# Attention kernel on 8 cores: a new split of chunk 0's passes (8, 8 and 16 tiles), with GpSimd taking every second low half in two of them

**Profile.** One profiled execution on the slowest core, in us unless ns is written; L12 is line 12 of the kernel. 1 busy time (PEld: TensorE's weight loads), 2 busy tenths in 40 slices (PEclk: granted clock), 3 DMA queues, 4 the chain that ended last, 5 costly groups with the idle time before them and its releaser, 6 DMA issues.

```text
span 429.0 us, 10638 instructions; the slowest of 8 cores (427.5 to 429.0 us)
## 1 busy us (share of the span) xinstructions
PE 413.8 (96%) x3368; PEld 273.4 (64%) x3368; DVE 367.5 (86%) x625; ACT 318.6 (74%) x619; POOL 64.1 (15%) x69
## 2 busy tenths in 40 slices
PE   7998898999999999999999999999999999999996
PEld 6654455656666666666666666666667666666664
DVE  5969869999888998899989998899999998966655
ACT  4956786678877777767777677777777777778893
POOL 5524744141411010000000010001000100000000
PEclk9999989999999999999999999999999999999998
DMA  7701000000000010002000110001000200010201
GB/s 184 252 12 46 3 2 1 2 2 3 2 2 0 21 57 2 2 2 73 3 2 2 38 38 2 3 21 55 2 2 2 75 2 1 2 46 32 74 2 38
DMA packets 9732, 11.87 MB, mean 28 GB/s; under 512 B 3646, under 2 KB 4752, under 8 KB 9680
## 3 DMA queue, kind: packets, MB, share of 16 engines
q1 hardware_dynamic: 9492, 11.01, 9.2%
q10 hardware_dynamic: 188, 0.19, 0.2%
HBM read 7.81 MB, written 3.15 MB: 26 GB/s over the span
## 4 chain that ended last, share of the span: by engine, by line
PE 87%; DVE 5%; issue 3%; ACT 2%; DMA 1%; POOL 0%; SPq 0%; DVEq 0%; ACTq 0%; POOLq 0%
PE acc_bank L668 29%; PE m_bank L540 13%; PE s_bank L643 12%; PE s_bank L630 12%; PE s_bank L631 12%; DVE part_max L982 3%; DMA x_stage<-x_parts 1%; PE y_bank L718 1%; PE y_bank L716 1%; PE y_bank L717 1%; PE y_bank L704 1%; DVE p_lo L1096 1%; PE y_bank L601 1%; ACT p_hi L881 1%; PE acc_bank L561 0%
## 5 line engine op out<-in xcount | busy, mean ns | idle before, releaser
L881 ACT ACTIVATE p_hi<-s_bank 128x512 f16<-128x512 f32 x255 | 151.5, 594 | 88.7 <-PE s_bank L643 88.5
L1096 DVE TENSOR_TENSOR p_lo<-s_bank,p_hi 128x512 f16<-128x512 f32 x247 | 169.3, 685 | 38.1 <-ACT s_bank L889 36.1
L982 DVE TENSOR_REDUCE part_max<-m_bank 128x1 f32<-128x512 f32 x256 | 172.3, 680 | 8.7 <-PE m_bank L540 8.2
L889 ACT ACTIVATE s_bank<-s_bank 128x512 f32<-128x512 f32 x247 | 147.4, 597 | 0.0
L668 PE MATMUL acc_bank<-v_ops,p_hi 128*128 128x193 f16 x1024 | 147.0, 246 | 0.2
L668 PE MATMUL acc_bank<-v_ops,p_lo 128*128 128x97 f16 x1024 | 141.0, 207 | 0.2 <-DVE p_lo L1096 0.2
L668 PEld LDWEIGHTS acc_bank<-v_ops,p_hi 128*128 128x128 f16 x1024 | 100.1, 98 | 14.6 <-issue 1.2
L668 PEld LDWEIGHTS acc_bank<-v_ops,p_lo 128*128 128x128 f16 x1024 | 98.9, 97 | 16.2 <-issue 4.9
L540 PE MATMUL m_bank<-q_hi,k_hi 96*128 96x512 f16 x256 | 97.7, 382 | 7.5 <-DVE part_max L982 6.4
L643 PE MATMUL s_bank<-k_hi,q_hi 98*128 98x512 f16 x255 | 97.4, 382 | 0.0
L630 PE MATMUL s_bank<-k_lo,q_hi 96*128 96x512 f16 x255 | 97.0, 380 | 0.1
(11 more groups left out here) (167 smaller groups left out, 270.4 us busy)
## 6 DMA issues: line engine op xcount, KB each, us to landing
x_stage<-x_parts SPq DMA_DIRECT2D x16, 256.0 KB, 7.3
y_sb<-x SPq DMA_DIRECT2D x8, 384.0 KB, 3.6
y<-y_sb SPq DMA_DIRECT2D x14, 192.0 KB, 2.1
y<-y_sb SPq DMA_DIRECT2D x4, 96.0 KB, 1.9
k_hi<-max_rows SPq DMA_DIRECT2D x20, 1.0 KB, 2.0
k_hi<-k_hi SPq DMA_DIRECT2D x2, 96.0 KB, 2.1
w_in<-w_parts ACTq DMA_DIRECT2D x1, 144.0 KB, 3.1
w_in<-w_parts SPq DMA_DIRECT2D x1, 144.0 KB, 3.3
```

What stands on the lines that cost most here:

```text
L881: nc.scalar.activation(p_hi[:, g % P_RING, :], s, ACT.Exp, bias=P_SHIFT, scale=exp_scale)
L889: nc.scalar.activation(full, s, ACT.Exp, bias=P_SHIFT, scale=exp_scale).then_inc(p_done, 1)
L982: nc.vector.tensor_reduce(part_max[:, kt, qb:qb + 1], m_bank[number % M_RING][:, :], axis=AX.X, op=ALU.max).then_inc(max_taken, 1)
L1096: nc.vector.tensor_tensor(p_lo[:, g % P_RING, :], s_bank[g % S_RING][:, :], p_hi[:, g % P_RING, :], ALU.subtract).then_inc(p_lo_done, 1)
```

**Starting point.**

- median of 3 runs: 431.58 us
- the profiled execution: 430.56 us, span of its slowest core 429.0 us
- TensorE matmul: 413.8 us busy, 96%
- VectorE: 367.5 us, 86%
- ScalarE: 318.6 us, 74%
- GpSimd: 64.1 us, 15%

**Reference program.**

```python
t = jnp.einsum('bchw,oc->bohw', x, Wt) + bt[None, :, None, None]
Q, V, K = t[:, :L], t[:, L:2 * L], t[:, 2 * L:]        # each (B, 96, N)
score = jnp.einsum('bcq,bck->bqk', Qf, Kf) / jnp.asarray(RDK, x.dtype)   # RDK = sqrt(96)
index = jax.nn.softmax(score, axis=1)                  # over the queries
out = jnp.einsum('bcq,bqk->bck', Vf, index).reshape(B, L, H, W)
out = jnp.einsum('bchw,oc->bohw', out, Wd) + bd[None, :, None, None]
return out + x
```

**Patch.** Chunk 0's passes take 8, 8 and 16 tiles instead of 8, 12 and 12. In the second and third of them GpSimd takes the low halves of every second tile, and its list is reordered around them. The low products of the first two tiles are issued ahead of the loop (`LO_AHEAD`), and the turning of v and the splitting of q, k and v are placed anew. The number of products, maxima and exponentials is the same.

```diff
--- before.py
+++ after.py
@@ -64,6 +64,7 @@
     WARM_BETWEEN = 6
 
     S_RING = 3
+    LO_AHEAD = 2
     M_RING = 2
     P_RING = 5
     LAG = 2
@@ -71,7 +72,7 @@
 
 
 
-    FIRST_QBS = (0, 2, 5, CHUNKS)
+    FIRST_QBS = (0, 2, 4, CHUNKS)
     FIRST = len(FIRST_QBS) - 1
     PASSES = [(0, KT * a, KT * b) for a, b in zip(FIRST_QBS, FIRST_QBS[1:])] + [(c, 0, QT) for c in range(1, CHUNKS)]
     LAST_PASS = len(PASSES) - 1
@@ -94,17 +95,15 @@
     Y_USES = [(name[0], int(name[1:])) for name in "v0 v1 v2 v3 v4 v5 v6 v7 f0 k5 k6 k7".split()]
 
 
-    Y_AT = {(0, 2): ("v", 2), (0, 6): ("v", 3),
-            (1, 1): ("v", 4), (1, 5): ("v", 5), (1, 9): ("v", 6),
-            (2, 1): ("v", 7),
+    Y_AT = {(0, 2): ("v", 2), (0, 6): ("v", 3), (1, 1): ("v", 4), (1, 5): ("v", 5), (2, 1): ("v", 6), (2, 5): ("v", 7),
             (3, 6): ("k", 5), (3, 11): ("k", 6), (3, 16): ("k", 7)}
-    FACTOR_AT = (2, 3)
-    WD_AT = (2, 6)
-
-    RAW_HI_AT = {(0, 0): ("q", 5), (0, 2): ("q", 6), (0, 4): ("q", 7), (0, 6): ("k", 1), (2, 3): ("k", 2),
-                 (2, 8): ("k", 3), (3, 2): ("k", 4)}
-    RAW_COPY_AT = {(1, 0): ("q", 5), (1, 2): ("q", 6), (1, 4): ("q", 7), (1, 7): ("k", 1), (2, 4): ("k", 2),
-                   (2, 9): ("k", 3), (3, 3): ("k", 4)}
+    FACTOR_AT = (2, 7)
+    WD_AT = (2, 9)
+
+    RAW_HI_AT = {(0, 0): ("q", 5), (0, 2): ("q", 6), (0, 4): ("q", 7), (0, 6): ("k", 1), (2, 8): ("k", 2),
+                 (2, 12): ("k", 3), (3, 2): ("k", 4)}
+    RAW_COPY_AT = {(0, 7): ("q", 4), (1, 2): ("q", 5), (1, 4): ("q", 6), (1, 6): ("q", 7), (2, 3): ("k", 1),
+                   (2, 10): ("k", 2), (2, 14): ("k", 3), (3, 3): ("k", 4)}
 
 
 
@@ -131,7 +130,7 @@
         return due[r % 2:r % 2 + 1], due[2 + r % 2:3] if r % 2 == 0 else due[3:]
 
 
-    POOL_LO = list(range(BASE[1]))
+    POOL_LO = [*range(BASE[1]), *range(BASE[1] + 1, BASE[FIRST], 2)]
 
     TURN_AT = [QT - 8] * LAST_PASS + [6]
     PROJECT_AT = [[QT - 5, QT - 1]] * LAST_PASS + [[10, 13]]
@@ -466,40 +465,59 @@
             copied_v_lo(0)
 
             pool.wait_ge(max_rows_done, 2)
-            for i in range(2, 5):
-                copy_lo("q", i)
+            copy_lo("q", 2)
+            copy_lo("q", 3)
             copied_v_lo(1)
-            for g in range(4):
-                pool_lo(g)
+            pool_lo(0)
+
+            pool.wait_ge(max_rows_done, 4)
+            pool_lo(1)
+            pool_lo(2)
             copied_v_lo(2)
-            for g in range(4, 8):
-                pool_lo(g)
+            pool_lo(3)
+            pool_lo(4)
+            pool_lo(5)
             copied_v_lo(3)
+            pool_lo(6)
+            pool_lo(7)
             first_parts(0)
+            copy_lo("q", 4)
+            copied_v_lo(4)
+            pool_lo(9)
             copy_lo("q", 5)
-            copied_v_lo(4)
+            pool_lo(11)
             copy_lo("q", 6)
+            pool_lo(13)
+            copied_v_lo(5)
             copy_lo("q", 7)
-            copied_v_lo(5)
-            copy_lo("k", 1)
-            copied_v_lo(6)
+            pool_lo(15)
             pool.wait_ge(wd_landed, 16)
             pool.wait_ge(scale_step, V_POWER_KNOWN)
             nc.gpsimd.tensor_tensor(wd_in[0:L, :], wd_in[0:L, :], v_power[0:L, :].broadcast_to([L, C]), ALU.mult)\
                 .then_inc(wd_scaled, 1)
             first_parts(1)
+            copied_v_lo(6)
+            pool_lo(17)
+            pool_lo(19)
+            copy_lo("k", 1)
+            pool_lo(21)
             copied_v_lo(7)
-            copy_lo("k", 2)
+            pool_lo(23)
             pool.wait_ge(first_joined, FIRST - 1)
             pool.wait_ge(factor_done, 1)
             nc.gpsimd.tensor_tensor(acc_first[:, :, :, 0:L + 1].rearrange("p f s v -> p (f s) v"),
                                     acc_first[:, :, :, 0:L + 1].rearrange("p f s v -> p (f s) v"),
                                     first_factor[:, :].unsqueeze(2).broadcast_to([P, (FIRST - 1) * KT, L + 1]),
                                     ALU.mult).then_inc(first_joined, 1)
+            pool_lo(25)
             pool.wait_ge(wd_scaled, 1)
             pool.wait_ge(wd_hi_done, 1)
             nc.gpsimd.tensor_tensor(wd_lo[:, :], wd_in[:, :], wd_hi[:, :], ALU.subtract).then_inc(wd_done, 1)
+            pool_lo(27)
+            copy_lo("k", 2)
+            pool_lo(29)
             copy_lo("k", 3)
+            pool_lo(31)
 
             for c in range(CHUNKS - 1):
                 if c == 1:
@@ -727,6 +745,7 @@
             spread_stats()
             make_tile("q", 6)
             make_tile("v", 6)
+            turn_v(0)
             max_product(0, 0)
             max_product(0, 1)
             make_tile("q", 7, 0, 2)
@@ -734,7 +753,6 @@
             make_tile("q", 7, 2, 4)
             max_product(0, 3)
             make_tile("q", 7, 4, 5)
-            turn_v(0)
             max_product(0, 4)
             make_tile("v", 7, 0, 2)
             max_product(0, 5)
@@ -749,6 +767,8 @@
             max_product(1, 1)
             make_tile("k", 4)
             turn_v(1)
+            for g in range(LO_AHEAD):
+                lo_scores(g)
             for n in range(2, EARLY_MAXES):
                 max_product(1, n)
 
@@ -762,7 +782,8 @@
                     if g == TILES - 1:
                         last_scores()
                         continue
-                    lo_scores(g)
+                    if g >= LO_AHEAD:
+                        lo_scores(g)
                     hi_scores(g)
                     for of, n in maxima_at(p, r)[0]:
                         max_product(of, n)
@@ -919,14 +940,14 @@
             raw_to_sbuf("q", 6)
             tile_hi("q", 1)
             raw_to_sbuf("v", 6)
+            turned_v_hi(0)
             raw_hi("q", 2)
             raw_hi("q", 3)
-            turned_v_hi(0)
             raw_to_sbuf("q", 7)
+            raw_copy("q", 2)
+            raw_copy("q", 3)
+            raw_to_sbuf("v", 7)
             raw_hi("q", 4)
-            raw_to_sbuf("v", 7)
-            for i in range(2, 5):
-                raw_copy("q", i)
             raw_to_sbuf("k", 3)
             raw_to_sbuf("k", 4)
             turned_v_hi(1)
```

**Effect.** Change in run time: +0.5%.

The changed kernel takes 433.54 us (median of 6 runs, 433.30 to 434.12) against 431.47 us for the kernel before (6 runs): ratio 1.005, 95% interval 1.0037 to 1.0063, so 2.1 us slower. The forecast was 428.1 us.

A forecast was written before the change was run, and what follows sets the result against it. TensorE was taken as the bound away from chunk 0. Of chunk 0's 13 us extra, 5 us were maxima, 3 us turning v and the factor, about 5 us loss; 3.5 us regained gave 428.1 us, range 425.3 to 431.2.

The forecast's parts named there:

- At most about 5 us can come back, 3.5 us of them will.: Chunk 0: about 5 of 13 extra us are loss, most from 50 to 70 us; the change regains 3.5 us.
- The 3 us set aside for turning v and for the factor: Chunk 0: an estimated 3 us of the 13 us extra, counted as added by turning v and the factor.
- Low halves queued behind copies give some back around the pass boundaries.: Chunk 0's pass boundaries: in-order GpSimd's low halves queue behind copies waiting for ScalarE, so 3.5 of 5 us return.
- The way to the other side: a late low half costs 0.5 us at each of 12 tiles, 434 us.: Chunk 0: late GpSimd low halves hold accumulation and ScalarE's spare buffers, 6 us against 3.5 gained; slower had chance 0.10.
- the thin stretch: Chunk 0, 50 to 70 us: only 8 tiles finish, most of the 5 us loss; pass 1's earlier row helps.
- VectorE's load bounds chunk 0, so taking 8.2 us off it helps, and TensorE's 6.4 us wait for maxima mostly goes.: Chunk 0: VectorE, busy 9.3 to 9.7 of 10 us, loses 12 low halves, 8.2 us; TensorE's 6.4 us wait mostly goes.
- Pass 1 needs fewer maxima, so its row arrives earlier.: Chunk 0, pass 1: 8 maxima instead of 12 before its first tile, so its row arrives about one pair earlier.
- The later chunks stay as they are.: After chunk 0: no change expected; TensorE bounds the kernel there at 1.40 us per score tile.

**Why the prediction was wrong.**

**The main cause.** The changed kernel is 2.1 us slower (433.54 against 431.47 us) because GpSimd's longer in-order list opens two gaps in TensorE's stream between tiles 9 and 14, and TensorE's granted clock falls to half behind them. The first gap, 2.15 us, waits for GpSimd's low half of tile 9, which stands behind the sum of pass 0 and two copies. The second, 1.31 us, waits for VectorE, whose two tiny instructions for pass 2's row of maxima took 2.00 and 0.99 us instead of 0.17 each beside unbroken GpSimd work. (These are the slowest core's. The first gap is 2.14 or 2.15 us on every core, the second between nothing and 1.32 us.) Then come 6.8 us at half clock on six of eight cores, up to 3.4 us lost, where the kernel before has 3.4 us at half clock on five cores, up to 1.7 us lost. With tile 9's half moved to the front and GpSimd held until the row was written, both gaps and the half clock were gone and the kernel took 428.19 us; with only the one or only the other it took 432.58 and 433.35 us; with the 12 low halves back on VectorE it took 428.80 us.

**"At most about 5 us can come back, 3.5 us of them will."** The size was about right for the idea, not for this list: with both spots mended the changed kernel is 2.8 us under the kernel before on the same chip (2.4 by the ratio). The 3 us set aside for turning v and for the factor had no row behind them; in the trace of the kernel before the five turnings held TensorE for 2.0 us in all and the factor for about 0.5. The failed step is the next one.

**"Low halves queued behind copies give some back around the pass boundaries."** The failed step. The mechanism was named, and its size was the wrong term of the sum: it was taken as 1.5 of 5 us, and it came to more than the whole gain. From tile 8 to tile 15 the changed kernel takes 19.09 us where the one with both spots mended takes 13.36: 5.7 us. Of that, TensorE's two gaps make 2.65 us (2.15 and 1.31 against 0.31 and 0.50), and the rest, 3.1, is about the half clock's 3.42. The forecast rested this step on 16.0 and 11.8 us of GpSimd's waits for ScalarE, which stand elsewhere: they are the low parts of k1 to k3 at 74, 92 and 101 us and of k5 to k7 behind chunk 0 (timeline of GpSimd, kernel before):

```profile
74.34 1.16 POOL L445 TENSOR_TENSOR k_lo<-x_stage,k_hi 96x512 f16<-96x512 f32 x1 [2.88 <-ACT x_stage L846]
91.82 1.15 POOL L445 TENSOR_TENSOR k_lo<-x_stage,k_hi 96x512 f16<-96x512 f32 x1 [3.94 <-ACT x_stage L846]
...
130.24 1.15 POOL L445 TENSOR_TENSOR k_lo<-copied,k_hi 96x512 f16<-96x512 f32 x1 [7.44 <-ACT copied L827]
```

What held tile 9's half was a sum that waited for VectorE, and the work between it and that sum.

**"The way to the other side: a late low half costs 0.5 us at each of 12 tiles, 434 us."** Close in time by luck, as the form was another. Only two of the twelve tiles show it clearly, tile 9 with 2.15 us and tile 17 with 1.03 us, both right behind a pass boundary, where the sum of the pass before stands ahead of them in GpSimd's list. The 1.03 us one is still there in the kernel of 428.19 us. The price is in the long gaps behind pass 0 and the clock behind them, not in twelve small ones.

**What the forecast left out: the stalled row and the clock.** No term of the sum held either. Both could be read in the trace of the kernel before: VectorE's row instructions for pass 1, at 49.65 and 50.51 us, took 0.74 and 0.99 us for four columns, TensorE waited 1.74 us, and the granted clock of 50 to 60 us was 0.83. The forecast saw 50 to 70 us as the thin stretch and put it down to VectorE's load and the row of pass 1 coming late.

**"VectorE's load bounds chunk 0, so taking 8.2 us off it helps, and TensorE's 6.4 us wait for maxima mostly goes."** Mostly wrong. VectorE is busy 9.3 to 9.7 of 10 us from 60 to 100 us in the kernel before, and yet, with both spots mended, having the 12 low halves on GpSimd measured only 0.6 us less than having them on VectorE (428.19 against 428.80 us, ratios whose intervals overlap). Tiles 8 to 15 are faster with GpSimd (13.36 against 14.45 us), tiles 15 to 31 are not (28.82 against 28.59). The wait for maxima fell to 3.7 us in the changed kernel and to 3.2 with both spots mended, about half; it was 4.1 us even with the low halves on VectorE.

**"Pass 1 needs fewer maxima, so its row arrives earlier."** The changed kernel did reach tile 8 sooner (14.27 us after tile 0 instead of 16.23). But 1.65 of those 2 us are the half clock, which three cores of the kernel before escaped (14.57 us). And the kernel before with one wait added, still with 12 maxima for pass 1, did it in 13.19 us and took 428.88 us. So keeping GpSimd off VectorE's row instructions is enough for all of it, and no gain of the smaller maximum was shown. The changed list does the same for pass 1's row, at the price of a 1.27 us gap in TensorE's stream; no run took that wait out of it.

**"The later chunks stay as they are."** Right: from tile 31 to the last tile both kernels take 316.6 to 316.8 us. The low products issued ahead and the score banks that come free earlier weren't tested by themselves.

Open: how the loss between tiles 8 and 15 of the changed kernel divides between its two gaps and the clock, as no core of it kept the full clock. Where one did, the gap alone was worth 2.7 us (GpSimd held quiet for the row, 16.10 against 13.36 us) or 1.5 to 1.8 us (tile 9's half first), and the half clock 1.0 to 2.5 us on top. Why the clock falls on some cores and not on others with the same program is open too.

**What to carry to other kernels.**

When work moves to an idle engine, read its in-order list at the pass boundaries: what it must wait for there stands ahead of the new work, and the new work is now on TensorE's path. Look for tiny VectorE instructions that last as long as a GpSimd instruction, and hold GpSimd for their few tenths of a microsecond where a row of maxima hangs on them; one such wait was worth 2.4 us of 431 here (ratio 0.9945). Look then whether GpSimd's own results come too late for it: such a hold cost TensorE 1.27 us in one spot, and in another it lengthened a gap from 2.15 to 3.10 us. And mend such gaps together before judging either: each alone left the kernel within the scatter of the changed one (ratios to the kernel before of 1.0034 and 1.0062 against 1.0050), and the pair brought it to 0.9945.

**What the runs showed of the hardware.**

- VectorE's two instructions that make a row of maxima, on 128x4 elements in SBUF, took 0.16 or 0.17 us with GpSimd idle and 0.64 to 2.00 us where a GpSimd instruction was running at their start, ending within 0.04 us of the end of a GpSimd instruction. The 2.00 us one did not get its turn between two GpSimd instructions that followed each other without a gap; it sat through the second whole. In the kernel before, the 0.74 us one did get it at such a seam (50.37 us). VectorE's long maxima read from PSUM kept their 0.68 us beside the same work.
- TensorE's granted clock fell from 1.00 to 0.50 (2.4 to 1.2 GHz) after a single visible gap of 1.74 us in a stretch in which it was busy 2.51 of 4 us, on five of eight cores, while the other three, with the same program and a gap of the same size, kept it. One core kept it through a gap of 2.34 us (tile 9's half first) and one through 3.09 us (GpSimd held quiet). The Trainium skill, page "TensorE: Matmul & The Clock Gate", section "What's actually happening", says that the clock has these two levels and is set by how busy the engine has been; the trace agrees in that the granted clock went between 1.00 and 0.50 and fell behind the gaps. A fall that takes 1.7 us by the granted clock made the same tiles 1.0 to 2.0 us longer, and the slowest of eight cores sets the time.
